# Second attention: keys prepared a block earlier, in transfers of their own

**Profiler page.** One profiled execution on the slowest core, in us unless ns is written; L12 is line 12 of the kernel. 1 busy time (PEld: TensorE's weight loads), 2 busy tenths in 40 slices (PEclk: granted clock), 3 DMA queues, 4 the chain that ended last, 5 costly groups with the idle time before them and its releaser, 6 DMA issues. The chain is left out here.

```text
span 1886.7 us, 54510 instructions
## 1 busy us (share of the span) xinstructions
PE 1514.0 (80%) x20702; PEld 1191.7 (63%) x20703; DVE 1229.9 (65%) x3814; ACT 785.9 (42%) x1451; POOL 442.3 (23%) x457
## 2 busy tenths in 40 slices
PE   5899996679999447777787777777785699999998
PEld 4777775579999436666676666566674355555554
DVE  3777776546666446767686777777765655566654
ACT  3555554233333124444354444444442344444443
POOL 1345545700000253333333333224200000000000
PEclk9999997799999768878788878888887799999999
DMA  2222221452222366555454645455520100000000
GB/s 85 66 78 69 77 77 37 118 66 70 70 70 70 84 110 109 99 90 102 86 102 91 103 86 103 82 100 102 85 45 2 32 6 11 11 11 11 11 11 17
DMA packets 126846, 125.10 MB, mean 66 GB/s; under 512 B 14324, under 2 KB 97268, under 8 KB 126536
## 3 DMA queue, kind: packets, MB, share of 16 engines
q1 hardware_dynamic: 108968, 99.06, 25.6%
q0 software_dynamic: 9248, 19.25, 4.6%
q10 hardware_dynamic: 8448, 4.20, 0.8%
HBM read 79.25 MB, written 43.19 MB: 65 GB/s over the span
## 5 line engine op out<-in xcount | busy, mean ns | idle before, releaser
L2034 PE MATMUL d_bank<-d_prod,d_w_f 128*128 128x512 f32 x320 | 175.0, 629 | 10.6 <-DVE d_prod L1943 9.5
L1535 PEld LDWEIGHTS c_bank<-c_q_ops,c_k_ops 96*128 96x128 bf16 x4096 | 129.5, 99 | 62.6 <-issue 52.2
L1535 PE MATMUL c_bank<-c_q_ops,c_k_ops 96*128 96x16 bf16 x4096 | 130.9, 180 | 38.5 <-issue 38.4
L1426 DVE TENSOR_TENSOR c_att<-c_bank,c_pos 32x64 f32<-32x64 f32 x512 | 127.9, 250 | 47.4 <-PE c_bank L1616 23.6
L1814 ACT ACTIVATE d_hid<-d_bank 128x512 f32<-128x512 f32 x160 | 95.0, 594 | 146.3 <-PE d_bank L2027 127.4
L1269 ACT ACTIVATE c_sc<-c_bank 128x512 f32<-128x512 f32 x128 | 76.4, 597 | 186.0 <-PE c_bank L1544 185.8
L1946 DVE TENSOR_TENSOR d_prod<-d_hid,d_bank 128x512 f32<-128x512 f32 x128 | 87.5, 684 | 96.2 <-ACT d_hid L1814 96.2
L971 PE MATMUL e_bank<-w_w,e_hT 128*128 x1152 | 140.5, 275 | 0.2 <-DVE e_hT L928 0.2
L928 DVE TENSOR_SCALAR e_hT<-e_bank,w_b 128x256 f32<-128x256 f32 x288 | 119.3, 477 | 32.6 <-PE e_bank L48 32.6
L46 PE MATMUL d_bank<-d_xT_h,d_w_h 128*128 128x512 f32 x192 | 140.5, 732 | 0.0
L971 PEld LDWEIGHTS e_bank<-w_w,e_hT 128*128 128x128 f32 x1152 | 135.1, 192 | 0.4 <-issue 0.4
(11 more groups left out here) (353 smaller groups left out, 3706.2 us busy)
## 6 DMA issues: line engine op xcount, KB each, us to landing
c_k_ops<-c_k_parts SPq DMA_DIRECT2D x96, 256.0 KB
c_q_ops<-c_q_parts SPq DMA_DIRECT2D x96, 128.0 KB, 3.7
e_xs<-x_slots SPq DMA_DIRECT2D x72, 128.0 KB, 2.1
y_slots<-e_y SPq DMA_DIRECT2D x72, 128.0 KB, 1.8
c_k_parts<-c_k_p SPq DMA_DIRECT2D x16, 512.0 KB
a_ctx_f<-in_ctxT SPq DMA_DIRECT2D x16, 256.0 KB, 2.9
x<-in_x SPq DMA_DIRECT2D x16, 256.0 KB, 3.1
w_w<-in_w SPq DMA_DIRECT2D x16, 256.0 KB
```

The source lines that it names most:

```text
L1426: ins = dve.tensor_tensor(att[k * SQ:(k + 1) * SQ, bs, t], out[:, k // 2, :, t], pos[u * SQ:(u + 1) * SQ, :, k, bs].rearrange("p t b -> p ...
L1535: pe.matmul(out[:, b // 2, h, :, b % 2], k_ops[:, par, h, bb * 2 * S:(bb + 1) * 2 * S], q_ops[:, par, h, bb // 2, t0:t0 + QT, bb % 2], sta ...
L2034: pe.matmul(ps_out[par][:], w_f[:, at:at + D], prod[:, b, :], start=u == 0, stop=u == UNITS - 1).then_inc(m["prod_free"], 1)
```

**Old kernel.**

| | us |
|---|---|
| median of 3 runs | 1879.03 (1877.56 to 1880.28) |
| profiled execution, its own time | 1888.4 |
| profiled execution, span | 1886.7 |
| TensorE matmuls busy | 1514.0 (80%) |
| TensorE weight loads busy | 1191.7 (63%) |
| VectorE busy | 1229.9 (65%) |
| ScalarE busy | 785.9 (42%) |
| GpSimd busy | 442.3 (23%) |

**Task.**

```python
q, k, v = proj(query, Wq, bq), proj(key, Wk, bk), proj(value, Wv, bv)   # key = value = ctx_1024
A = jnp.einsum('bhtd,bhsd->bhts', q, k)
Brel = jnp.einsum('bhtd,tsd->bhts', q, pos_k)
scores = jnp.where(mask[:, None] == 0, neg, (A + Brel) / math.sqrt(DK))
attn = jnp.where(mask[:, None] == 0, 0.0, jax.nn.softmax(scores, axis=-1))
x = jnp.einsum('bhts,bhsd->bhtd', attn, v) + jnp.einsum('bhts,tsd->bhtd', attn, pos_v)
return x.transpose(0, 2, 1, 3).reshape(b, -1, F) @ Wo.T + bo
```

**Modification.** The keys are projected one block earlier: ScalarE makes the high part of the context for block s + 2 in group 6 of block s, GpSimd the low part, TensorE multiplies in group 6, and ScalarE writes k_f at the start of group 7. VectorE casts the first part at the end of group 7 and the second in group 0 of the next block; GpSimd makes the remainder and the third part. The three key parts are stored in one transfer at the start of a block and loaded by six; the queries' parts follow as before. The semaphores of queries and keys are apart. The context for block s + 2 is loaded from ScalarE's queue once the values' product of block s is done (group 4), into one semaphore per half. The additive mask is made ahead of the variances. TensorE's waits for k_ready move along.

```diff
-            eng.wait_ge(m["qk_p1"], 2 * n + 2 - i)
-            eng.tensor_tensor(f, f, part[:, 0, :], ALU.subtract).then_inc(m["qk_r1"], 1)
+            eng.wait_ge(m[("q_p1", "k_p1")[i]], n + 1)
+            eng.tensor_tensor(f, f, part[:, 0, :], ALU.subtract).then_inc(m[("q_r1", "k_r1")[i]], 1)
 
         def third_part(eng, n, i):
             f, part = (q_f[:], k_f[:].rearrange("p b h s -> p (b h s)"))[i], (q_p, k_p)[i]
-            eng.wait_ge(m["qk_p2"], 2 * n + 2 - i)
-            eng.tensor_tensor(part[:, 2, :], f, part[:, 1, :], ALU.subtract).then_inc(m["qk_p3"], 1)
+            eng.wait_ge(m[("q_p2", "k_p2")[i]], n + 1)
+            eng.tensor_tensor(part[:, 2, :], f, part[:, 1, :], ALU.subtract).then_inc(m[("q_p3", "k_p3")[i]], 1)
 ...
-                def load_inputs(n, par):
-                    sp.dma_start(ctx_f[:, par, :], g.d["ctxT"][:, bass.ds(n * W, W)]).then_inc(m["ctx_loaded"], 16)
+                def load_context(n, par):
+                    sp.dma_start(ctx_f[:, par, :], g.d["ctxT"][:, bass.ds(n * W, W)]).then_inc(ctx_loaded[par], 16)
+
+                def load_mask(n):
                     sp.dma_start(mask_i[:], g.d["maskT"][:, bass.ds(n * W, W)]).then_inc(m["mask_loaded"], 16)
 
-                def spread(n, par):
-
-                    for i, x, store in ((1, k_p, k_scratch), (0, q_p, q_scratch)):
-                        stored, loaded = (m["q_stored"], m["q_loaded"]) if i == 0 else (m["k_stored"], m["k_loaded"])
-                        for j, (ready, parts) in enumerate((("qk_p1", range(0, 1)), ("qk_p3", range(1, 3)))):
-                            sp.wait_ge(m[ready], 2 * n + 2 - i)
-                            some = slice(parts.start, parts.stop)
-                            sp.dma_start(store[some].rearrange("i p n -> p i n"), x[:, some, :]).then_inc(stored, 16)
-                            sp.wait_ge(stored, 16 * (2 * n + j + 1))
-                            for t, term in enumerate(TERMS):
-                                if term[i] in parts:
-                                    to = (q_ops[t * DP:(t + 1) * DP, par, :, :, :, :].rearrange("k h b t c -> k h (b t c)"),
-                                          k_ops[t * DP:(t + 1) * DP, par, :, :])[i]
-                                    sp.dma_start(to, store[term[i]].rearrange("(hp c) n -> c hp n", c=DP)).then_inc(loaded, 16)
-
-                load_inputs(0, 0)
-                spread(0, 0)
+                def spread(n, par, i):
+
+                    if i == 1:
+                        sp.wait_ge(m["k_p3"], n + 1)
+                        sp.dma_start(k_scratch.rearrange("i p n -> p i n"), k_p[:]).then_inc(m["k_stored"], 16)
+                        sp.wait_ge(m["k_stored"], 16 * (n + 1))
+                        for t, term in enumerate(TERMS):
+                            sp.dma_start(k_ops[t * DP:(t + 1) * DP, par, :, :],
+                                         k_scratch[term[1]].rearrange("(hp c) n -> c hp n", c=DP)).then_inc(m["k_loaded"], 16)
+                        return
+                    for j, (ready, parts) in enumerate(((m["q_p1"], range(0, 1)), (m["q_p3"], range(1, 3)))):
+                        sp.wait_ge(ready, n + 1)
+                        some = slice(parts.start, parts.stop)
+                        sp.dma_start(q_scratch[some].rearrange("i p n -> p i n"), q_p[:, some, :]).then_inc(m["q_stored"], 16)
+                        sp.wait_ge(m["q_stored"], 16 * (2 * n + j + 1))
+                        for t, term in enumerate(TERMS):
+                            if term[0] in parts:
+                                sp.dma_start(q_ops[t * DP:(t + 1) * DP, par, :, :, :, :].rearrange("k h b t c -> k h (b t c)"),
+                                             q_scratch[term[0]].rearrange("(hp c) n -> c hp n", c=DP)).then_inc(m["q_loaded"], 16)
+
+                load_context(0, 0)
+                load_mask(0)
+                load_context(1, 1)
+                spread(0, 0, 1)
+                spread(0, 0, 0)
 
                 def body(s, par, first, last):
                     if last:
                         return
-                    sp.wait_ge(m["v_done"], s + 1)
                     sp.wait_ge(m["mask_ready"], s + 1)
-                    load_inputs(s + 1, 1 - par)
-                    spread(s + 1, 1 - par)
+                    load_mask(s + 1)
+                    spread(s + 1, 1 - par, 1)
+                    spread(s + 1, 1 - par, 0)
 ...
-                def prepare(n, par):
-                    ctx_low(pool, n, par)
-                    rest(pool, n, 1)
-                    third_part(pool, n, 1)
-                    if exists(n + 1):
-                        fetch(n + 1)
-                    rest(pool, n, 0)
-                    third_part(pool, n, 0)
 
                 pool.memset(nil[:], 0.0).then_inc(m["cleared"], 1)
                 pool.wait_ge(m["cleared"], 1)
                 pool.sem_inc(m["fenced"], 1)
                 fetch(0)
                 fetch(1)
+                ctx_low(pool, 1, 1)
+                rest(pool, 1, 1)
 
                 def body(s, par, first, last):
-                    if not last:
-                        prepare(s + 1, 1 - par)
+                    if last:
+                        return
+                    third_part(pool, s + 1, 1)
+                    if exists(s + 2):
+                        fetch(s + 2)
+                    rest(pool, s + 1, 0)
+                    third_part(pool, s + 1, 0)
+                    if exists(s + 2):
+                        ctx_low(pool, s + 2, par)
+                        rest(pool, s + 2, 1)
 
                 slots(pool, body, lambda: None)
 
             @block.scalar
             def _(act):
+                def load_context(n, par):
+                    act.dma_start(ctx_f[:, par, :], g.d["ctxT"][:, bass.ds(n * W, W)]).then_inc(ctx_loaded[par], 16)
+
                 def ctx_high(n, par):
-                    act.wait_ge(m["ctx_loaded"], 16 * n + 16)
+                    act.wait_ge(ctx_loaded[par], 16 * (n // 2) + 16)
                     if since(n, 1):
                         act.wait_ge(m["k_done"], n)
                     act.activation(ctx_h[:], ctx_f[:, par, :], ACT.Copy).then_inc(m["ctx_hi"], 1)
 ...
                 keys(0)
                 root_of(0)
                 x_high(0)
+                ctx_high(1, 1)
                 queries(0)
+                keys(1)
 
                 def body(s, par, first, last):
                     for i in range(GROUPS):
+                        if i == GROUPS - 1 and exists(s + 2):
+                            keys(s + 2)
                         copy_scores(s, i)
+                        if i == GROUPS - 2 and exists(s + 2):
+                            ctx_high(s + 2, par)
                         if not last:
-                            if i == 0:
-                                ctx_high(s + 1, 1 - par)
-                            if i == 1:
-                                keys(s + 1)
                             if i == LAG:
                                 root_of(s + 1)
                             if i == LAG + 1:
                                 queries(s + 1)
                         if i == LAG + 2:
                             act.wait_ge(m["v_done"], s + 2)
+                            if exists(s + 2):
+                                load_context(s + 2, par)
                             values(0)
                         if i == LAG + 3:
                             values(1)
 ...
                         if not last:
+                            if i == 0:
+                                second_part(s + 1, 1)
                             if i < TOP:
                                 combine(s + 1, i)
                             if i == 1:
                                 dve.wait_ge(m["summed"], TOP * (s + 2))
-                                first_part(s + 1, 1)
                                 if exists(s + 2):
                                     note(s + 2)
                             if i == LAG:
                                 statistics(s + 1)
                                 dve.wait_ge(m["taken"], s + 2)
-                                second_part(s + 1, 1)
+                                additive_mask(s + 1, 1 - par)
                                 aggregate(s + 1)
-                                additive_mask(s + 1, 1 - par)
                                 normalise(s + 1)
                                 x_low(s + 1)
 ...
+                        if i == GROUPS - 1 and exists(s + 2):
+                            first_part(s + 2, 1)
 ...
                 queries(0)
+                pe.wait_ge(m["q_ready"], 1)
+                keys(1)
 
                 def all_weights(n):
 
@@ -1657,20 +1681,10 @@
                             pe.wait_ge(m["xT_lo"], s + 2)
                         for group in behind(s, i, 1, first):
                             score_transposes(*group)
-                        if not last:
```

(33 more changed lines are left out.)

**Forecast.** The prediction took TensorE's instruction stream, taking turns with VectorE, as the bound. Its terms, 28 + 8 - 20 - 23 = -7 us, gave 1872 us, range 1846 to 1896.

**Outcome.** The edit cost 8.6% of the run time.

The changed kernel takes 2038.28 us (median of 4 runs, 2033.97 to 2043.14) against 1878.3 us for the kernel before in the same comparison: a ratio of 1.0857 (95% interval 1.0823 to 1.089), about 160 us more. The forecast was 1872 us.

What follows compares the result with a forecast made beforehand.

Steps and rivals of the forecast that it cites:

- The keys' burst falls into position values that wait for VectorE anyway.: In front of the score matmuls: of 38.4 us idle time, 23 us taken as gained, as the burst falls into existing waits.
- The opposite risk: Burst beside gathers of y only moves pauses, keys' product also waits for its context: 1895 us; chance of slower 0.34.
- Less waiting at a block's start and in front of the scores: TensorE's idle time: about 20 of 33.2 us go at block starts, 23 of 38.4 us before score matmuls.
- The keys' product waits for the chain of score copy, high part and low part.: Group 6: TensorE waits for ScalarE's copy and high part, GpSimd's low part; about 2.0 us a block, 28 us over 14.
- VectorE's share: Group 0's wait for GpSimd's subtraction and the earlier mask, evened by two moved casts: about 0.6 us a block, 8 us.
- the mask's own work: On VectorE, the 2.41 us mask stands ahead of the variances instead of beside the root.

**Why the prediction was wrong.**

The main cause of the 160 us is that the change issues the keys' six loads of 256 KB in one go, just ahead of the position values (the 256 small matmuls of probabilities and position values in each block), where TensorE takes instructions fastest. The packets that bring TensorE's next instructions do not get through in time, and it stands up to 12.5 us a block between two matmuls that wait for no data. In the 14 blocks with the burst the last two instruction packets ahead of its going on began 10.9 to 14.5 us apart, in the kernel before 4 to 9.2. The idle time there rose from 49.8 to 154.7 us over the second attention. With the six loads issued one after the other, and nothing else altered, it was 29.1 us and the kernel took 1924.7 us instead of 2038.3, with 1881.2 for the kernel before in the same comparison: 113.6 us, over two thirds of the loss. There the packets began 4 to 5.1 us apart.

Point by point:

- **"The keys' burst falls into position values that wait for VectorE anyway."** This step failed. It priced the burst at nothing, and counted 23 us as gained, on slack that was hardly there. Before, TensorE's waits for VectorE's xn, the input of the next product behind the position values, came to 6.5 us over the whole second attention, 0.94 us in the block read; with the 2.35 us that TensorE already stood inside the position values there, a pause of some 3.3 us would have been free. The burst's pauses were 9.3 to 12.5 us: in one block, xn was done at 1021.44 us and TensorE came back at 1031.85. Before, three loads left ahead of the position values and, in the block read, the other three behind them, 10 us later. Two bursts of three in the changed kernel gave 87.4 us of pause and 1970.1 us; the six loads held back until after the position values, 18.8 us there and 1958.7 us, with about 60 us of pauses now in front of other matmuls.
- **The opposite risk was named too small.** It said that the pauses might only move, which would give 1895 us. They grew: TensorE's pauses without a releaser in the position values, the scores and the openings of groups were 121.4 us together before and 173.0 after; the range ended at 1896.
- **Less waiting at a block's start and in front of the scores** was right in direction and size: 33.2 to 6.6 us (20 forecast as won) and 38.4 to 11.7 (23 forecast). With the loads one after the other, where the large pause is gone, the two are 15.5 and 22.4 us, so 17.7 and 16.0 won. The reading behind it was right for the scores: each of the 27 pauses ended within 3.3 us of the start of an instruction packet. It was half right for the block starts, which were read as waits for operands: 5 of the 12, 16.6 of the 33.2 us, ended 1.7 to 1.8 us after an instruction packet had landed. A block took 47.7 us, not 44; no term used that.
- **The keys' product waits for the chain of score copy, high part and low part.** This term was right: forecast 28 us, measured 31.0 in 14 waits of 2.2 us each. With the high part made one group earlier it was 0.8 us.
- **VectorE's share was mis-sized.** The forecast had 8 us; the waits of the maxima's subtraction for VectorE rose from 15.9 to 63.1 us. The forecast counted moved work, not what runs beside it. 29.3 us of the 63.1 (14 waits) stand where GpSimd's third part of the keys now runs next to VectorE's adding of y in groups 0 and 1, and where TensorE needs a result from VectorE every 2.5 us:

```profile
1009.08 3.00 DVE L1371 SCALAR_TENSOR_TENSOR x<-c_y,gates,x 128x128 f32 x4
1009.24 2.17 POOL L1156 TENSOR_TENSOR c_k_p<-c_k_f,c_k_p 128x1024 bf16<-128x1024 f32 x1 [0.91 <-DVE c_k_p L1415]
...
1012.33 0.61 PE L1590 MATMUL c_bank<-k_max_t,k_pick 128*128 128x128 bf16 x4 [2.14 <-DVE k_max_t L1432]
...
1013.33 1.14 DVE L1371 SCALAR_TENSOR_TENSOR x<-c_y,gates,x 128x128 f32 x4
```

L1371 is the adding of y, L1156 GpSimd's third part, L1590 the subtraction of the maxima on TensorE. Four such additions took 3.00 us beside GpSimd and 1.14 us alone, and TensorE waited 2.14 us. Over the second attention one addition that overlaps GpSimd's work on the keys took 1.28 us (median of 28), one that does not 0.35 us (median of 84). The Trainium skill, page "SBUF — State Buffer", section "Who interferes with whom", says that a VectorE instruction with two SBUF inputs contends with a GpSimd instruction that reads SBUF; the trace agrees with its 3.00 against 1.14 us. With the keys' second cast back in group 2, and the loads one after the other, no addition overlapped and all waits for the maxima together were 31.7 us. Another 28.6 us (15 waits) of the 63.1 stand behind VectorE's long work on the attention output (c_att), with no GpSimd work on the keys beside them:

```profile
1043.71 4.20 DVE L1445 TENSOR_TENSOR c_att<-c_bank,c_pos 32x64 f32<-32x64 f32 x16 [1.95 <-PE c_bank L1638]
...
1049.27 0.40 PE L1590 MATMUL c_bank<-k_max_t,k_pick 128*128 128x128 bf16 x4 [1.86 <-DVE k_max_t L1432]
```

In the kernel before all 15.9 us were of this kind. That they grew may be because TensorE, with fewer pauses in front of the scores, comes to them sooner; no run shows it.

A rough tally of TensorE's waits, in us: position values +104.9, maxima +47.2, low part +31.0, attention matmuls on VectorE +18.5, block starts -26.6, scores -26.7, xn -6.5, together +142. Over the whole profiled execution its idle time rose by 124.4 us (372.7 to 497.1), as it waited less elsewhere. TensorE's own busy time rose by 23.7 us (1514.0 to 1537.7) for the same 20702 matmuls: between 860 and 1400 us the granted clock was 0.84 of full before, 0.76 after and 0.81 with the loads one after the other, so a TensorE that stood still more often also ran longer at 1.2 instead of 2.4 GHz. The two rises, 124.4 and 23.7, make up the 148.1 us between the two profiled spans (1886.7 and 2034.8).

What stays open: whether the number of loads in flight or the rate at which their bytes arrive holds the instruction packets up, and how the 43.5 us divide that remain with the loads one after the other. In that kernel the low-part wait (31.0) and the waits for the maxima (60.8) are as in the changed one, but the attempt to remove both, with the high part a group earlier and the second cast back in group 2, took the low-part wait to 0.8 us and the maxima to 31.7 and delayed the queries' transfers: TensorE stood 202.7 us at the openings of groups and the kernel took 2013.1 us.

**What to carry to other kernels.**

In this kernel large transfers held up TensorE's own instruction supply. In an unrolled kernel, look at where TensorE takes small matmuls fastest, and keep bursts of loads from lying across it, or let each load wait for the one before. Idle time marked "issue" between two matmuls of one group, with the DMA digits at 9, is the sign; here every such pause in the position values ended 2.2 to 4.1 us after the start of an instruction packet. It is not slack to hide a burst in, because it grew with the burst: 29.1, 87.4 and 154.7 us with one, three and six loads issued together. And when several transfers share an in-order queue, moving or pacing one moves all behind it: price the last of the queue, not only the one that is moved.

**What was not expected of the hardware.**

- No instruction packet moved in the 12 us from 1016 to 1028 us, with the key loads' queue at 95.1% of the DMA engines' time, while 64 packets of GpSimd's gathers did move. The Trainium skill, page "DMA: Bandwidth & Descriptors", section "Queues, rings and completion order", says that each DMA engine goes round the queue rows packet by packet; by that an instruction packet would come through the burst after little delay. The measurement differs, at least for the packet that TensorE lacked, and it decides: TensorE ran dry at 1020.3 us and the packet began at 1028.6. When the packet was asked for, no row shows.
- The additive mask, 64x512 from int32 to bf16 on VectorE, took 2312 ns (median of 14) in the kernel before, where GpSimd's third part of the keys ran beside it, and 464 ns after, where nothing of GpSimd's arithmetic did. The forecast had counted one such 2.41 us as the mask's own work.

The mask's instructions in the kernel before, then after (duration ns min/median/max):

```profile
L1378 DVE TENSOR_SCALAR k_mask<-c_mask_i x14: 2300/2312/2469, 733.7 to 1359.0; 64x512 bf16<-64x512 int32 x14
```

```profile
L1397 DVE TENSOR_SCALAR k_mask<-c_mask_i x14: 453/464/560, 721.7 to 1498.8; 64x512 bf16<-64x512 int32 x14
```
